# A DLRM tower on one core: the third tile of 128 samples becomes two tiles of 64

### Which function is being tuned?

```python
e = jnp.stack([tbl_0[ids[:, 0]], ..., tbl_31[ids[:, 31]]], axis=1)   # [512, 32, 256]
iu, ju = jnp.triu_indices(32, k=1)
z = jnp.einsum('bnd,bmd->bnm', e, e)[:, iu, ju]                     # [512, 496]
h = jnp.concatenate([z, dense_ctx], axis=1)                         # [512, 512]
h = jnp.maximum(h @ W_top1 + b_top1, 0.0)                           # 512 -> 512
h = jnp.maximum(h @ W_top2 + b_top2, 0.0)                           # 512 -> 256
y = h @ W_top3                                                      # 256 -> 1
```

### What was edited?

Tile 2 (blocks 8 to 11) becomes tile 2 (blocks 8, 9) and tile 3 (blocks 10, 11); the last two tiles become 4 and 5. Blocks 12 to 15 stay the paired ones, so every block's dot products are as before. The layout of the tile of blocks 8 and 9 stands at the end of section 10, its layers 1, 2 and 3 in sections 11, 12 and 13; those of blocks 10 and 11 stand in sections 12, 13, 14 and 14, where the tile of 128 had them. In `times`, a tile of two blocks takes each 128-column weight block as two matmuls of 64 columns; the trace records every matmul twice, so a piece of layer 1 (one `layer1(t, n)`) shows as x8 for a tile of 128 and as x16 for one of 64, and so does a piece of layer 2. The second condition says in which sections a second step of transposes goes ahead of the dots; it now leaves out sections 11 and 12 too.

```diff
-TILE_BLOCKS = (4, 4, 4, 2, 2)
+TILE_BLOCKS = (4, 4, 2, 2, 2, 2)
 TILES = len(TILE_BLOCKS)
 
-PAIRED = (0, 3, 4)
+PAIRED = (0, 4, 5)
 FIRST_BLOCK = tuple(sum(TILE_BLOCKS[:t]) for t in range(TILES + 1))
@@
             for b in range(BLOCKS - 1):
                 more = turn_next(b)
-                if b <= TILE_BLOCKS[0] or b % TILE_BLOCKS[0] in (0, 3):
+                if not any(b - FIRST_BLOCK[t + 1] in (1, 2) for t in range(last - 1)):
 
                     more = more and turn_next(b)
```

### What did one profiled run look like?

One profiled execution on the slowest core, in us unless ns is written; L12 is line 12 of the kernel. 1 busy time (PEld: TensorE's weight loads), 2 busy tenths in 40 slices (PEclk: granted clock), 3 DMA queues, 4 the chain that ended last, 5 costly groups with the idle time before them and its releaser, 6 DMA issues.

```text
span 150.2 us, 5691 instructions
## 1 busy us (share of the span) xinstructions
PE 138.4 (92%) x2470; PEld 116.9 (78%) x2470; DVE 62.9 (42%) x150; ACT 78.2 (52%) x195; POOL 101.9 (68%) x110
## 2 busy tenths in 40 slices
PE   5999999999999999999999979799967899799974
PEld 5788888888888889878987758698745699688863
DVE  0588988887777324222133211133011122232452
ACT  3746989698977143892325872233883131123200
POOL 4777877777777777777777777777777777771000
PEclk9999999999999999999999999999999999999999
DMA  3989999988997963333334333434333333332000
GB/s 92 267 210 387 367 344 310 264 296 224 336 396 212 409 183 107 109 107 106 110 105 111 104 108 110 111 103 114 108 110 107 110 102 108 104 109 67 2 4 1
DMA packets 11066, 24.91 MB, mean 166 GB/s; under 512 B 3105, under 2 KB 4001, under 8 KB 10786
## 3 DMA queue, kind: packets, MB, share of 16 engines
q0 software_dynamic: 4992, 13.64, 30.4%
q1 hardware_dynamic: 6050, 10.92, 22.5%
HBM read 24.54 MB, written 0.00 MB: 163 GB/s over the span
## 4 chain that ended last, share of the span: by engine, by line
PE 81%; DMA 7%; issue 4%; POOL 3%; DVE 2%; SPq 1%; ACT 1%; DVEq 0%
PE dots_ps L349 19%; PE turned_ps L294 15%; PE dots_ps L313 15%; PE laid_ps L313 15%; PE h_ps L391 13%; DMA x<-tables,rows_sb 5%; POOL x L280 3%; PE laid_ps L379 2%; DMA row_of_sb<-row_of 2%; PE h_ps L425 1%; DVE pairs L658 1%; ACT xt L542 1%; DVE pairs L660 1%; PE turned_ps L391 1%; PE dots_ps L391 0%
## 5 line engine op out<-in xcount | busy, mean ns | idle before, releaser
L280 POOL DMA_INDIRECT x<-tables,rows_sb x104 | 101.2, 973 | 32.8 <-issue 26.5
L542 ACT COPY xt<-turned_ps 128x256 f32<-128x256 f32 x90 | 28.8, 380 | 44.2 <-PE turned_ps L294 44.1
L294 PE MATMUL turned_ps<-ident,x 128*128 128x128 f32 x208 | 32.9, 281 | 4.1 <-DMA x<-tables,rows_sb 3.4
L349 PE MATMUL dots_ps<-xt 128*32 128x32 f32 (+1 forms) x1536 | 33.5, 208 | 2.1 <-issue 1.9
L349 PEld LDWEIGHTS dots_ps<-xt 128*32 128x32 f32 (+1 forms) x1536 | 28.4, 119 | 8.5 <-issue 7.0
L294 PEld LDWEIGHTS turned_ps<-ident,x 128*128 128x128 f32 x208 | 23.0, 141 | 9.2 <-DMA x<-tables,rows_sb 3.2
L629 DVE TENSOR_SCALAR hot<-picks_sb,row_of_sb 128x512 fp32r<-128x512 int16 x48 | 23.0, 508 | 9.2 <-PE laid_ps L313 3.2
L658 DVE COPY_PREDICATED pairs<-kept_sb,dots_ps 128x128 f32<-128x128 int32 (+3 forms) x17 | 6.3, 369 | 45.2 <-PE dots_ps L349 42.9
L566 ACT CAST high<-loads 128x512 fp32r<-128x512 f32 x24 | 15.3, 636 | 6.6 <-DMA loads<-picked 6.1
L636 DVE TENSOR_TENSOR low<-h_ps,high 128x512 fp32r<-128x512 f32 x24 | 16.3, 680 | 1.0 <-ACT h_ps L570 1.0
L391 PE MATMUL h_ps<-z,loads 128*128 128x128 f32 (+1 forms) x176 | 16.0, 255 | 0.4 <-issue 0.4
(11 more groups left out here) (45 smaller groups left out, 80.4 us busy)
## 6 DMA issues: line engine op xcount, KB each, us to landing
loads<-picked SPq DMA_DIRECT2D x24, 256.0 KB, 4.8
x<-tables,rows_sb POOLq DMA_INDIRECT x104, 3.7
pairs<-zeros SPq DMA_DIRECT2D x2, 512.0 KB, 6.1
dense_sb<-dense SPq DMA_DIRECT2D x1, 1024.0 KB, 9.7
loads<-w SPq DMA_DIRECT2D x1, 1024.0 KB
picks_sb<-picks SPq DMA_DIRECT2D x6, 128.0 KB, 5.5
loads<-w SPq DMA_DIRECT2D x1, 512.0 KB
rows_in<-rows SPq DMA_DIRECT2D x1, 92.0 KB, 6.3
```

Source lines behind the costliest of these rows:

```text
L280: nc.gpsimd.indirect_dma_start(x[:, g % X_SLOTS, :], None, tables, bass.IndirectOffsetOnAxis(rows_sb[:, g:g + 1], 0)).then_inc(gathered[g ...
L294: last_one = nc.tensor.transpose(turned_ps[i % 2][:, to:to + P], x[:, g % X_SLOTS, h * P:(h + 1) * P], ident[:, :])
L349: last_one = nc.tensor.matmul(bank[u * wide:(u + 1) * wide, g * wide:(g + 1) * wide], ins, ins, start=(h == 0), stop=(h == HALVES - 1))
L542: return nc.scalar.copy(xt[:, :, begin:begin + BLOCK, o * QUAD:(o + 1) * QUAD], source.rearrange("p (h s f) -> p h s f", h=HALVES, f=QUAD))
```

### What were the times without the change?

| | before |
|---|---|
| median (lowest to highest) of 3 runs | 151.23 us (151.23 to 152.91) |
| profiled execution: own time, span | 151.98 us, 150.2 us |
| PE (matmul) busy | 138.4 us, 92% |
| POOL (gathers) busy | 101.9 us, 68% |
| ACT, DVE busy | 78.2 us, 62.9 us |
| granted TensorE clock | 1.00 |
| chain that ended last | PE 81%, DMA 7%, issue 4%, POOL 3%, DVE 2% |

### What happened to the run time?

Run time stayed within half a per cent, down by 0.42%.

Measured beside each other on one chip, the kernel after takes 150.93 us (median of 20 runs, 150.24 to 151.92), the kernel before 151.80 us (150.54 to 154.93). The ratio is 0.9958, 95% interval 0.9938 to 0.9977: a small gain of 0.6 us, clear of the noise. The profiled execution of after took 151.03 us, its span is 149.2 us (before: 150.2 us).

The account below looks back on a forecast made before the run. The prediction took TensorE, busy without a gap after its gather wait ending at 128.75 us, to set the end. Of 0.84 us less work behind it, 0.3 to 0.84 us was kept: 151.23 - 0.6 = 150.6 us, range 150.0 to 151.6.

Parts of the forecast that it names:

- the last 0.84 us: Behind the wait ending at 128.75 us: second layer-2 piece 1.09 to 0.47 us, layer 3 0.42 to 0.20 us.
- The work added in sections 10 to 12 costs nothing.: Sections 10 to 12: some 3.4 us added, mostly taken by 2.5 us of gather waits, the rest covered in section 13.
- Gather 98 is the next narrow place, and lands at 132.5 us.: After the 128.75 us wait: gather 98 starts at 128.35 us, takes 4.17 us; 0.3 to 0.84 us can be kept.
- What is freed in section 13 only makes the wait at 128.75 us longer.: Section 13: 2.3 us less work only lengthens the gather wait ending at 128.75 us, the gather stream being unchanged.
- The way to a slower kernel: Half tiles' ReLUs due sooner, TensorE waits for VectorE, 1.2 us backlog survives: 152.0 us; slower by over 2%, chance 0.02.
- The sum: Whole kernel: 151.23 us less 0.6 us gives 150.6 us; the rest of the tail is the same work.
- The start of the sum: Whole kernel before the change: 151.23 us, from which the predicted gain of 0.6 us was taken.

### Why was the prediction right in size, and where its reasoning was too simple?

**The main cause.** The change makes the layer work in sections 13 and 14, just ahead of the last gathered rows, shorter, so TensorE comes to these rows earlier. Five pieces of layers 1 and 2 shrink there from 1.09 to 0.47 us (3.1 us), and behind them one more layer-2 piece and layer 3 shrink by 0.84 us. The gathers are numbered 0 to 103. The transposes of gather 98 start at 131.85 us instead of 132.77 us, and from there both kernels need the same 17.4 us to the end. That is 0.9 us between the two profiles. Over 20 runs of each, the ratio is 0.9958 (0.9938 to 0.9977), 0.6 us. That the shorter pieces do it is shown by the old kernel with those five alone at half size (half of the samples left out), with no split of the tile and no work added elsewhere: its ratio was 0.9947 (0.9914 to 0.9981). That what stands behind gather 98 counts in full is shown by the new kernel with 0.94 us of layer work added in section 15: the stretch from that gather's transposes to the end grew by 0.95 us, and its ratio rose to 1.0022 (0.9997 to 1.0046). What the last 0.84 us give alone is less sure. With only the last layer-2 piece and layer 3 of the old tile at half size the ratio was 0.9929 (0.9888 to 0.9969), but the medians of all runs, 151.60 and 152.14 us, give 0.9965.

**"The work added in sections 10 to 12 costs nothing."** Right in the outcome. The first wait for a gather in these sections moved from 109.78 us to 115.60 us, the waits there were filled, and the dot products of section 13 started at 117.87 instead of 117.72 us. Computing two layer-1 pieces of section 11 twice, 1.2 us more, left the new kernel at 150.61 us, ratio 0.9907 (0.9880 to 0.9935). One size was off: the added pieces took up to 0.61 us each there, not 0.47 us.

**"Gather 98 is the next narrow place, and lands at 132.5 us."** The place is right in the new kernel's own two profiles, the time was 0.8 us too late: it started at 128.45 us as reckoned (128.35 us) but took 3.27 us, not the 4.17 us borrowed from another gather, and landed at 131.71 us. So all of the 0.84 us could be kept in that execution, with 0.60 us of wait left over. TensorE had gained more than 0.84 us by then, because the wait at 128.80 us was gone: gather 95 took at most 2.9 us instead of 4.17 us. Taking 2.1 us more out of the layers of sections 13 and 14 gave 150.70 us, beside the 150.61 us, on the same chip, of the new kernel with 1.2 us of work added in section 11, so no further gain was seen. But this landing is not the last gate in every execution: with two pieces of section 11 computed twice, the trace has the transposes of gather 98 at 131.28 us without a wait, and the last wait at 129.76 us.

**"What is freed in section 13 only makes the wait at 128.75 us longer."** This is the step that failed. It took one execution for all. With layer 1 and the first layer-2 piece of the old tile at half size, all of it ahead of that gate (the landing of gather 95, for which TensorE waited), the old kernel's ratio was 0.9947 (0.9914 to 0.9981), and of the 3.1 us removed only 0.9 us returned as a wait. Its trace shows the other course of events: a gather of section 12 lands late, TensorE, busy for 1.25 of the 3 us from 110 us on, waits 2.39 us, its granted clock falls to 0.50 from 115 to 118 us, the layout takes 1.94 instead of 1.08 us, and TensorE enters section 13 0.80 us later. The 0.89 us of wait that the profile of before shows at 128.80 us is a thin cushion, and in such an execution the pieces of section 13 are on the path. The trace of the old kernel with the last 0.84 us left out is such a one: its last wait for a gather is at 114.05 us. On the Trainium skill's page "TensorE: Matmul & The Clock Gate", section "What's actually happening", the clock between 1.2 and 2.4 GHz is set by how busy the array has been recently; this trace agrees in kind, with that sparse stretch ahead of the fall.

**Is the clock the cause, then?** Not by itself, but it may have a part. The new kernel ran at a granted clock of 0.999 or 1.00 in all 32 runs, the old one in 10 of the 64 runs beside the experiments. With the five pieces at half size, the old kernel's clock was below 0.999 in all 12 runs, and it still took 150.85 us, beside 152.14 us: shorter pieces gain without a full clock. With most of the layer work of sections 11 and 12 left out of the new kernel, the clock fell again in 10 of 12 runs; it had 2.7 us less to do and took 151.10 us, beside 151.34 us for the new kernel whole. In its profile a wait of 0.64 us behind the fall took the delay up, but its three runs with the lowest clock, 0.977, were its three slowest, at 151.77 to 152.37 us, against 150.46 and 150.62 us of its two at 1.00. An attempt to hold the clock up in the old kernel by doubling the dots of blocks 10 and 11 gave no answer, since it brought 3.7 us of standstill inside the dots; it took 1.0172 of the old kernel's time.

**The way to a slower kernel.** It was that TensorE would wait for VectorE's ReLUs. No wait of TensorE in the new kernel's profile is for a ReLU of the halved tiles; its only waits for VectorE are the two of the tail, 0.7 and 0.2 us, which the old kernel has too. The time given for this way, 152.0 us, is 150.6 + 1.2 = 151.8 us by the prediction's own terms.

**Where luck helped.** The sum took its 0.6 us from one execution whose last gate was set by a gather of 4.17 us, where the same gather took at most 2.9 us in the new kernel's profile, and left out both the executions in which TensorE is late from section 12 on and the clock. That the mean gain over all executions is 0.6 us as well was not worked out. The start of the sum, 151.23 us of three runs, was also low: over 20 runs the old kernel has 151.80 us.

**What stays open.** How the 0.6 us divide between executions with the gate at 128.75 us and executions late from section 12 on. On one chip the old kernel's runs at a clock of 0.999 or more had a median of 151.52 us (7 runs, 150.55 to 151.88), those below it 152.32 us (16 runs), the new kernel's 151.34 us (12 runs, 150.69 to 152.36). At a full clock the two kernels are thus only 0.2 us apart, which would give the clock a large share, but the spread is too wide to say so.

### What carries over to other kernels?

Where an engine alternates between its own work and waiting for a paced stream of transfers, price work by its place: find the last transfer that the end hangs on, and count in full only what stands between it and the end; work ahead of it is worth its time less the waits that follow. Which landing is the last gate changes from one execution to the next: the last wait for a gather ahead of this kernel's fixed 17.4 us stood at 114.05, 125.23, 127.86, 128.49, 128.80, 129.76 or 131.85 us, by the kernel's variant and the luck of the landings. Look at more than one execution before calling such a wait a cushion, for one late landing can use up 0.9 us of it. Moving work from just ahead of the last landings into earlier waits is worth little in the mean (here 0.4%), and when 2.1 us more were left out there, no further gain was seen.

### What did the runs show of the hardware?

- One late gather cost more than its wait: in the old kernel with 3.1 us of layer work left out of sections 13 and 14, after 2.39 us without work and a sparse stretch before it, TensorE's granted clock was 0.50 from 115 to 118 us, and a layout of 16 matmuls (32 records) took 1.94 instead of 1.08 us. The clock also fell behind shorter gaps: in the new kernel with 2.1 us of layer work left out of those sections, the clock was 0.50 from 125 to 131 us behind three us with TensorE busy for 1.7 us and no wait longer than 0.80 us.
- The time of a gather from its issue to its landing spreads widely in one execution of the kernel after, and with it the place of the gates moves from run to run. GpSimd's line has it:

```profile
DMA to landing us min/median/max: 2.7/3.5/7.8
```

- 128 more small matmul calls (256 records of matmuls) in two sections, the dots of two blocks taken twice, brought TensorE to a standstill of 3.7 us in four pauses, the longest 1.8 us, with nothing in the trace that they waited for. What caused the pauses was not tried.
